# Products of a constant tile in the gaps of the last router stage, ScalarE rectifying all of the first expert unit, and a numbering step moved by one unit

## The chip, the cores and the metric

One core of one Trainium2 chip runs the whole kernel as one launch. The metric is the device time of that launch in microseconds (us); the profile adds one execution in detail. Its engines are called PE (TensorE's products; PEld its weight loads), DVE (VectorE), ACT (ScalarE), POOL (GpSimd) and SP (the engine that issues most DMAs).

## The reference

A block of a transformer with adaptive layer norm: attention, then a mixture of experts in which each token goes to one of eight experts with at most 256 slots each. Here x is 2 x 1024 tokens of 128 features.

```python
h = _layernorm(x) * (1 + ca) + sa
x = x + ga * attention(h)          # 16 heads of 8, causal, layer norm on q and k
h = _layernorm(x) * (1 + cb) + sb
x = x + gb * moe(h)

def moe(xt):                       # T = 2048 tokens, E = 8, F = 512, C = T / E = 256
    probs = softmax(xt @ router_w)
    gate, idx = max(probs), argmax(probs)
    pos = cumsum(one_hot(idx)) - 1             # place in the queue of its expert
    dispatch = one_hot(idx) x one_hot(pos, C)  # a token beyond C gets nothing
    expert_inputs = dispatch.T @ xt
    hidden = relu(expert_inputs @ w1 + b1)
    return combine(hidden @ w2 + b2) * gate
```

## The kernel before

**Attention** runs first. It is cut into units (`TOTAL` of them): PE forms scores into one of three buffers psS (two banks of 512 columns each), ScalarE takes the exponential, POOL masks, PE multiplies by the values into psV. Most of the router's work is done in between, for stages of two or four token tiles.

**The last router stage** (`STAGES - 1`, two tiles of 128 tokens) has no attention beside it. Its loop over `STEPS` (PE's at the end of the main loop, DVE's the same) is a dialogue through psM. After the last unit PE turns the sums of the last round (`to_tokens`, L1483), DVE divides (`divide`, L1023, L1029), and then the steps follow:

- `turn`: PE transposes attn (L1503), DVE copies it to attnT (L1073).
- `project`: PE multiplies by Wo (L1508), DVE adds to xt (L1076), takes statistics, and centres h (L1056).
- `modulate`: DVE alone (L1091). Then `number(0)` gives the numbers of the rows to write back of the first four experts.
- `turn_h`: PE transposes h (L1503), DVE copies. Then PE's `rows_T(0)` and `rows_T(1)` (L1549) transpose the rows of the first two experts, and DVE's `take` (L1168) copies them to xeT.
- `logits`: PE multiplies by router_w (L1513), DVE forms maxima and the one-hot `oh` (L1097 to L1106), ScalarE the exponential. Then PE runs `hidden(0)` (L1562).
- `counts`: PE sums `oh` over the tokens (L1519 to L1527), DVE makes `slot` of it (L1127 to L1138), and POOL scatters the two tiles' rows to DRAM (L568). SP reads them back (L492, dispatched_last) for the second half of the slots.

**The expert units** are 16 (`UNITS`): eight experts for the first 128 slots, then eight for the second 128. In unit n, PE runs `rows_T(n+1)` (a transposition), `hidden(n)` (eight products into psS[n % 2], L1562) and `outputs(n-1)` (eight products into psS[2] or psM, L1615), in that order. ScalarE forms a factor (L745) and rectifies the first half of hidden(n) (L751). DVE runs `number` (only in units 1, 5, 9), `take(n+1)`, rectifies the second half (L1257), `factor(n)` (L1244) and `finish(n-1)` (L1237, L1238). POOL adds unit n's result to the output by an indirect DMA (L608) as soon as `finish(n)` is done.

`rows_T(n)` waits for the numbering of its group of four units (x_i), `outputs(n)` for both halves of the rectification (h_a, h_v), and `outputs(0)` and `outputs(1)` also for all of the router (t_v), since they write the banks that the router uses. `number` of groups 2 and 3 first adds the last tile's rows (`add_last`, L1147), which SP must have read back.

`keep_warm(count, dst)` (L1273) multiplies the constant tile `warmth` (ones, 128 x 512, bf16) by itself. Before the change it runs in the first 35 us only. `read_flag` loads a register from SBUF.

Of the kernel before, what the change touches and what calls it, by code (L numbers as in the profile page):

```python
# [9 lines left out]
ALU = mybir.AluOpType  # L10
ACT = mybir.ActivationFunctionType
AX = mybir.AxisListType

P = 128
# [15 lines left out]
def adaln_block(nc, x, Wk, Wq, Wv, Wo, bo, kln_w, kln_b, qln_w, qln_b,  # L30
# [6 lines left out]
    FC = F // P  # L37
# [4 lines left out]
    SPE = CAP // P  # L42
# [51 lines left out]
    TOTAL = len(WHERE)  # L94
# [11 lines left out]
    def runs(blocks, joins):  # L106

        found = []
        for k in range(len(blocks)):
# [8 lines left out]
    STAGE_ROUND = [2, 4, 6, 7, 8]  # L118
    BATCH = 4
    STEPS = ["turn", "project", "modulate", "turn_h", "logits", "counts"]  # L120
    AT = [(30, 0, "turn"), (32, 0, "project"), (34, 0, "rstd"), (36, 0, "centre"), (38, 0, "modulate"),
          (42, 0, "turn_h"), (46, 0, "logits"), (54, 0, "counts"),
          (78, 1, "turn"), (80, 1, "project"), (82, 1, "rstd"), (86, 1, "centre"), (88, 1, "modulate"),
# [3 lines left out]
          (127, 3, "modulate"), (128, 3, "turn_h"), (130, 3, "logits"), (138, 3, "counts")]  # L127
    ORDER = [(stage, step) for _, stage, step in AT if step not in ("rstd", "centre")] + [(STAGES - 1, step) for step in STEPS]
    ON_PE = [step for step in ORDER if step[1] != "modulate"]
    SIDE = {1: ("rows", 0), 8: ("bias", 0), 10: ("parts", 0), 14: ("parts", 1), 20: ("parts", 2), 24: ("parts", 3),  # L130
            40: ("bias", 1)}
    for n, stage, step in AT:
        SIDE[n] = (stage, step)
# [5 lines left out]
    def steps_before(n):  # L139

        return max([0] + [ORDER.index((stage, step)) + 1 for at, stage, step in AT
                          if at // 2 <= n // 2 and (stage, step) in ON_PE])

    def parts_before(n):

        return sum(k[0] == "parts" for at, k in SIDE.items() if at // 2 <= n // 2)
# [8 lines left out]
    GROUP = E // 2  # L155
# [8 lines left out]
    with ExitStack() as ctx:  # L164
# [3 lines left out]
        def ps(name, shape):  # L168
            return ctx.enter_context(nc.psum_tensor(name, shape, F32))

        def sem(name):
# [3 lines left out]
        psS = [ps(f"psS{i}", [P, 2, 512]) for i in range(NPS)]  # L175
# [40 lines left out]
        b1c = sb("b1c", [P, FC, E])  # L216
# [64 lines left out]
        hid = qkn[:, :, :, :].rearrange("p t a d -> p (t a d)")[:, 0:2 * FC * P].rearrange(  # L281
            "p (b f c) -> p b f c", b=2, f=FC)
# [69 lines left out]
        s_exp = sem("s_exp")  # L352
# [20 lines left out]
        h_mm = sem("h_mm")  # L373
        h_a = sem("h_a")
        h_v = sem("h_v")
        y_mm = sem("y_mm")
# [239 lines left out]
        def _(act):  # L616
# [12 lines left out]
            for t in range(4, NT):  # L629
                ins = nc.scalar.activation(xn[:, t, :], xt[:, t, :], ACT.Identity,  # L630
                                           bias=nw[:, 1, t:t + 1], scale=nw[:, 3, t:t + 1])
# [109 lines left out]
            for n, (half, e) in enumerate(UNITS):  # L741
                act.wait_ge(x_i, n // GROUP + 1)
                if n >= NY:
                    act.wait_ge(y_cp, n - NY + 1)
                nc.scalar.activation(yw[:, n % NY, :], modr[:, 0, 3, :], ACT.Copy,  # L745
                                     scale=xe[:, half, e, D + 1:D + 2]).then_inc(w_a, 1)
                act.wait_ge(h_mm, 2 * n + 1)
                if n >= 2:
                    act.wait_ge(y_mm, n - 1)
                for f in range(2):  # L750
                    ins = nc.scalar.activation(hid[:, n % 2, f, :], psS[n % 2][:, 0, P * f:P * f + P], ACT.Relu,  # L751
                                               bias=b1c[:, f, e:e + 1])
                ins.then_inc(h_a, 1)


# [1 line left out]
        def _(dve):  # L757
            chain = [0]
            V = nc.vector
# [68 lines left out]
            for t in range(4):  # L828
                ins = V.tensor_scalar(xn[:, t, :], xt[:, t, :], mv[:, t, 0:1], nw[:, 3, t:t + 1],
                                      ALU.subtract, ALU.mult)  # L830
# [13 lines left out]
            for a in range(2):  # L844
                ins = V.tensor_copy(wqk[:, a, :].rearrange("k (c r) -> k r c", r=NP),
                                    wcen[:, a, :].rearrange("k (r c) -> k r c", r=NP))
# [364 lines left out]
            wait_for_last = read_flag(dve, late, "late")  # L1211
            for step in STEPS:
                router(STAGES - 1, step)
# [32 lines left out]
                                            op0=ALU.mult, op1=ALU.add))  # L1246

            for n, (half, e) in enumerate(UNITS):
                if n % GROUP == 1 and n // GROUP + 1 < 2 * SPE:
                    number(n // GROUP + 1)  # L1250
                if 2 <= n + 1 < len(UNITS):
                    take(n + 1)
                dve.wait_ge(h_mm, 2 * n + 2)
                if n >= 2:
                    dve.wait_ge(y_mm, n - 1)
                for f in range(2, 4):
                    ins = V.tensor_scalar(hid[:, n % 2, f, :], psS[n % 2][:, 1, P * (f - 2):P * (f - 1)],  # L1257
                                          b1c[:, f, e:e + 1], 0.0, ALU.add, ALU.max)
                ins.then_inc(h_v, 1)
                factor(n)  # L1260
                if n >= 1:
                    finish(n - 1)
# [4 lines left out]
        def _(pe):  # L1267
            T_ = nc.tensor

            def keep_warm(count, dst):  # L1270

                for _ in range(count):
                    T_.matmul(dst, warmth[:, 0:P], warmth[:, :], start=True, stop=True)  # L1273
# [7 lines left out]
            for f in range(FC):  # L1281
                ins = T_.transpose(psM[:, 32 + E * f:32 + E * f + E],
                                   b1r[:, P * f:P * f + P], ident[0:E, 0:E])
# [10 lines left out]
            for t in range(4):  # L1294
                ins = T_.transpose(psN[:, P * t:P * t + P], xn[:, t, :], ident[:, :])
# [3 lines left out]
            for t in range(4):  # L1299
                ins = T_.transpose(psM[:, P * t:P * t + P], xn[:, 4 + t, :], ident[:, :])  # L1300
# [175 lines left out]
            def to_tokens(r, parts, steps):  # L1476
                pe.wait_ge(o_cp, r + 1)
                pe.wait_ge(o_n, r)
                if steps:
                    pe.wait_ge(t_v, steps)  # L1480
                pe.wait_ge(b_v, parts)
                for c in range(4):
                    ins = T_.transpose(psM[:, P * c:P * c + P], ots[:, r % 2, P * c:P * c + P], ident[:, :])  # L1483
                ins.then_inc(o_mm, 1)
# [66 lines left out]
            def hidden(n):  # L1551
                e = UNITS[n][1]
                pe.wait_ge(x_cp, n + 1)
                if n == 0:
                    pe.wait_ge(l_ffn, 64 * E)
                if n < 2:
                    pe.wait_ge(s_exp, TOTAL)
                else:
                    pe.wait_ge(h_a, n - 1)
                    pe.wait_ge(h_v, n - 1)  # L1560
                for f in range(FC):
                    ins = T_.matmul(psS[n % 2][:, f // 2, P * (f % 2):P * (f % 2) + P], w1s[:, e, P * f:P * f + P], xeT[:, n % 2, :],  # L1562
                                    start=True, stop=True)
                    if f % 2:
                        ins.then_inc(h_mm, 1)
# [4 lines left out]
            for n in range(0, TOTAL, 2):  # L1570
                if n + LEAD == FIRST[BATCH]:
                    with pe.If(general != 0):
                        maxima(1)
                for m in (n + LEAD, n + LEAD + 1):
                    if m < TOTAL:
                        scores(m)
                for m in (n, n + 1):
                    values(m)
                for m in (n, n + 1):
                    kind, k = SIDE.get(m, (None, 0))  # L1580
                    if kind == "parts":
                        transpose_parts(k, tokens_before(m))
                    elif kind not in (None, "rows", "bias"):
                        router(kind, k, tokens_before(m))
                for m in (n, n + 1):
                    if m in TOKENS_AT:
                        to_tokens(TOKENS_AT[m], parts_before(m), steps_before(m))
            to_tokens(NR - 1, 4, len(ORDER) - len(STEPS))

            pe.wait_ge(c_f2, 1)  # L1590
            wait_for_last = read_flag(pe, late, "late")
            for step in STEPS:
                router(STAGES - 1, step, NR)
                if step == "turn_h":
                    with pe.If(wait_for_last == 0):
                        rows_T(0)
                        rows_T(1)
                if step == "logits":
                    with pe.If(wait_for_last == 0):
                        hidden(0)  # L1600
# [5 lines left out]
            def outputs(n):  # L1606
                e = UNITS[n][1]
                pe.wait_ge(h_a, n + 1)
                pe.wait_ge(h_v, n + 1)
                if n < 2:  # L1610
                    pe.wait_ge(t_v, len(ORDER))
                else:
                    pe.wait_ge(y_cp, n - 1)
                for f in range(FC):
                    ins = T_.matmul((psN, psM)[n % 2][:, 0:D], hid[:, n % 2, f, :], w2s[:, e, D * f:D * f + D],  # L1615
                                    start=(f == 0), stop=(f == FC - 1))
                ins.then_inc(y_mm, 1)
# [34 lines left out]
```

## Time and profile before

| what | us |
|---|---|
| median of 3 runs | 236.11 |
| lowest, highest | 234.62, 236.47 |
| the profiled execution | 234.84 |
| its span, first to last instruction | 233.1 |

| engine | busy us (share of the span) |
|---|---|
| PE | 202.1 (87%) |
| ACT | 175.1 (75%) |
| DVE | 144.1 (62%) |
| POOL | 114.5 (49%) |

The mean granted clock of TensorE was 0.951. A busy share is a mean over stages with different limits: attention ends near 181 us, the last router stage runs from there to 195, and the expert units fill the rest. Starts in the rows are us from the start of the span.

### The profile page before, as it was taken

The numbers are of one execution on the slowest core, as the hardware profiler recorded it, in microseconds if no ns is written. First come the engines' busy times: TensorE is split into PE (matmuls) and PEld (weight loads), VectorE is DVE, ScalarE is ACT, GpSimd is POOL, SyncE is SP. The second block draws the span as 40 slices with busy tenths as digits, with TensorE's granted clock in tenths as the row PEclk, the third lists the DMA queues.
The fourth block names the chain that finished last, engine by engine and source line by source line (L and its number), as shares of the span: only waits on it lengthen the run. The fifth ranks groups of instructions, "written<-read, shape, count | busy, mean of one in ns | idle before, by whom it ended". The sixth has DMA issues, their size and how long they took to land.

```text
span 233.1 us, 7319 instructions
## 1 busy us (share of the span) xinstructions
PE 202.1 (87%) x2823; PEld 132.3 (57%) x2825; DVE 144.1 (62%) x531; ACT 175.1 (75%) x247; POOL 114.5 (49%) x197
## 2 busy tenths in 40 slices
PE   7897794998989999996999899999989459999960
PEld 2485661455445344422565677577757248999960
DVE  3899997958683973200138756653741577899860
ACT  2657596998989999997999988999989233444420
POOL 7047196677024150565666522743261303777883
PEclk9999798899999999999999999999999956999995
DMA  5870288694246650012221322342230070534332
GB/s 159 203 126 3 68 222 190 203 225 152 93 117 182 181 163 0 4 40 59 70 70 51 122 62 69 104 130 70 72 96 3 23 207 12 122 33 38 32 30 21
DMA packets 28061, 22.30 MB, mean 96 GB/s; under 512 B 2782, under 2 KB 26351, under 8 KB 28020
## 3 DMA queue, kind: packets, MB, share of 16 engines
q1 hardware_dynamic: 25012, 19.22, 31.3%
q0 software_dynamic: 3008, 2.54, 7.0%
q8 instruction: 26, 0.43, 0.8%
q14 instruction: 15, 0.12, 0.2%
HBM read 8.13 MB, written 5.34 MB: 58 GB/s over the span
## 4 chain that ended last, share of the span: by engine, by line
PE 57%; DVE 20%; ACT 9%; issue 5%; DMA 4%; POOL 3%; POOLq 1%; SPq 0%; ACTq 0%; DVEq 0%
PE psV L1469 23%; PE psS L1437 11%; ACT pbuf L731 8%; PE psS L1562 7%; PE psM L1615 3%; PE psS L1615 3%; PE psM L1503 2%; DMA stack<-parts 2%; PE psM L1508 2%; PE psM L1513 2%; DVE bst L779 2%; PE psM L1483 2%; DVE var L866 2%; DMA xt<-in_L_attn_x 2%; POOL parts L561 1%
## 5 line engine op out<-in xcount | busy, mean ns | idle before, releaser
L731 ACT ACTIVATE pbuf<-psS 128x1024 f32<-128x1024 f32 x144 | 134.6, 1069 | 10.5 <-PE psS L1437 8.8
L582 POOL TENSOR_SCALAR_AFFINE_SELECT pbuf<-pbuf 128x256 f32<-128x256 f32 x128 | 53.7, 440 | 70.6 <-ACT pbuf L731 70.0
L1469 PE MATMUL psV<-pbuf,vz 128*18 128x128 f32 (+1 forms) x1760 | 77.4, 310 | 3.0 <-ACT pbuf L731 1.9
L1469 PEld LDWEIGHTS psV<-pbuf,vz 128*18 128x18 f32 x1760 | 45.2, 98 | 26.8 <-issue 16.4
L1437 PE MATMUL psS<-stack 64*128 64x256 bf16 (+3 forms) x480 | 47.9, 297 | 4.9 <-DMA stack<-parts 1.9
L1437 PEld LDWEIGHTS psS<-stack 64*128 64x128 bf16 x480 | 17.0, 94 | 30.8 <-ACT pbuf L731 16.7
L608 POOL DMA_INDIRECT out<-sq,back x16 | 25.0, 1560 | 6.5 <-issue 4.2
L751 ACT ACTIVATE qkn<-psS,b1c 128x128 f32<-128x128 f32 x32 | 10.0, 363 | 16.9 <-PE psS L1562 16.8
L1562 PE MATMUL psS<-xeT,stack 128*128 128x128 f32 x128 | 19.0, 296 | 0.1
L568 POOL DMA_INDIRECT dispatched<-h,slot x14 | 13.8, 987 | 9.4 <-DVE slot L1138 5.7
L1562 PEld LDWEIGHTS psS<-xeT,stack 128*128 128x128 f32 x128 | 17.3, 210 | 0.5 <-DVE xeT L1168 0.5
L1015 DVE COPY ots<-psV 128x512 f32<-128x512 f32 x8 | 5.5, 690 | 19.3 <-PE psV L1469 19.3
L1073 DVE COPY attnT<-psM 128x512 f32<-128x512 f32 (+1 forms) x10 | 5.9, 585 | 10.7 <-PE psM L1503 10.7
L551 POOL TENSOR_SCALAR xn<-xt,mv,nw 128x128 f32<-128x128 f32 x8 | 6.2, 785 | 9.3 <-DVE nw L800 9.3
L1257 DVE TENSOR_SCALAR qkn<-psS,b1c 128x128 f32<-128x128 f32 x32 | 9.7, 345 | 1.2 <-PE psS L1562 0.2
L1307 PE MATMUL psS<-wqk,hT 128*128 128x256 f32 x32 | 9.2, 445 | 0.3 <-ACT hT L646 0.3
L1615 PE MATMUL psS<-stack,qkn 128*128 128x128 f32 x64 | 9.0, 285 | 0.3 <-issue 0.3
L779 DVE BATCH_NORM_STATS2 bst<-xt 128x6 f32<-128x128 f32 x32 | 6.9, 280 | 3.1 <-DMA xt<-in_L_attn_x 2.9
L1615 PEld LDWEIGHTS psS<-stack,qkn 128*128 128x128 f32 x64 | 8.2, 201 | 0.6 <-ACT qkn L751 0.6
L1615 PE MATMUL psM<-stack,qkn 128*128 128x128 f32 x64 | 8.5, 276 | 0.0
L866 DVE TENSOR_REDUCE var<-sq 128x64 f32<-128x512 f32 x8 | 8.2, 1079 | 0.3 <-ACT sq L653 0.3
L1273 PE MATMUL psS<-warmth 128*128 128x512 bf16 x21 | 7.0, 488 | 1.5 <-DVE warmth L804 1.5
(207 smaller groups left out, 264.4 us busy)
## 6 DMA issues: line engine op xcount, KB each, us to landing
stack<-parts SPq DMA_DIRECT2D x44, 128.0 KB, 2.7
stack<-in_L_ffn_w SPq DMA_DIRECT2D x32, 128.0 KB
stack<-spare SPq DMA_DIRECT2D x8, 256.0 KB, 5.9
dispatched<-zeros SPq DMA_DIRECT2D x8, 132.0 KB, 2.2
dispatched_last<-zeros SPq DMA_DIRECT2D x8, 132.0 KB, 3.2
xe<-dispatched SPq DMA_DIRECT2D x4, 264.0 KB, 4.3
xt<-in_L_attn_x SPq DMA_DIRECT2D x2, 512.0 KB, 4.0
out<-xt SPq DMA_DIRECT2D x3, 256.0 KB, 2.5
```

The costliest lines, as they stand in the source:

```text
L568: nc.gpsimd.indirect_dma_start(out=(xl_dram if stage == STAGES - 1 else xs_dram)[:, :], out_offset=bass.IndirectOffsetOnAxis(ap=slot[:, t: ...
L582: ins = nc.gpsimd.affine_select(out=v, in_=v, compare_op=ALU.is_ge, fill=0.0, base=0, pattern=[[0, 2], [1, P]], channel_multiplier=-1)
L608: nc.gpsimd.indirect_dma_start(out=out_rows, out_offset=bass.IndirectOffsetOnAxis(ap=back[:, half, e:e + 1], axis=0), in_=ye[:, n % NY, :] ...
L731: nc.scalar.activation(pbuf[n % NPB][:, :, :], psS[(n + 2) % NPS][:, :, :], ACT.Exp).then_inc(s_exp, 1)
L751: ins = nc.scalar.activation(hid[:, n % 2, f, :], psS[n % 2][:, 0, P * f:P * f + P], ACT.Relu, bias=b1c[:, f, e:e + 1])
L779: ins = V.bn_stats(bst[:, t, :], src(t))
L866: V.tensor_reduce(var[:, n, :].rearrange("p (c h) -> p c h", h=NP), sq[:, n % 2, :].rearrange("p (c s h) -> p c h s", s=HD, h=NP), AX.X, A ...
L1257: ins = V.tensor_scalar(hid[:, n % 2, f, :], psS[n % 2][:, 1, P * (f - 2):P * (f - 1)], b1c[:, f, e:e + 1], 0.0, ALU.add, ALU.max)
L1437: ins = T_.matmul(psS[(n + 2) % NPS][:, g, P * k:P * k + w], stack[b][rows, 1, p, j * P:j * P + P], stack[b][rows, 0, p, i * P:i * P + w], ...
L1469: ins = T_.matmul(psV[r0:r0 + 2 * VW, c[0] * P:(c[0] + len(c)) * P], vz[:, b * NT + j, p // 4, p % 2 * 2 + g, z:z + 2 * VW], src[:, at[0]: ...
L1562: ins = T_.matmul(psS[n % 2][:, f // 2, P * (f % 2):P * (f % 2) + P], w1s[:, e, P * f:P * f + P], xeT[:, n % 2, :], start=True, stop=True)
L1615: ins = T_.matmul((psN, psM)[n % 2][:, 0:D], hid[:, n % 2, f, :], w2s[:, e, D * f:D * f + D], start=(f == 0), stop=(f == FC - 1))
```

## The change

1. `keep_warm` is called in the last router stage: 4 products ahead of `to_tokens` of the last round, then as many as `GAPS` says ahead of each step of PE, in all 26. They go to psS[1], bank 0, and nobody reads them.
2. ScalarE rectifies all four parts of unit 0. DVE leaves unit 0 out, so its counter h_v is one lower from then on.
3. DVE runs `number(1)`, `number(2)`, `number(3)` in units 2, 6, 10 instead of 1, 5, 9.

```diff
--- before.py
+++ after.py
@@ -118,6 +118,7 @@
     STAGE_ROUND = [2, 4, 6, 7, 8]
     BATCH = 4
     STEPS = ["turn", "project", "modulate", "turn_h", "logits", "counts"]
+    GAPS = {"turn": 6, "project": 2, "modulate": 0, "turn_h": 11, "logits": 0, "counts": 3}
     AT = [(30, 0, "turn"), (32, 0, "project"), (34, 0, "rstd"), (36, 0, "centre"), (38, 0, "modulate"),
           (42, 0, "turn_h"), (46, 0, "logits"), (54, 0, "counts"),
           (78, 1, "turn"), (80, 1, "project"), (82, 1, "rstd"), (86, 1, "centre"), (88, 1, "modulate"),
@@ -747,9 +748,11 @@
                 act.wait_ge(h_mm, 2 * n + 1)
                 if n >= 2:
                     act.wait_ge(y_mm, n - 1)
-                for f in range(2):
-                    ins = nc.scalar.activation(hid[:, n % 2, f, :], psS[n % 2][:, 0, P * f:P * f + P], ACT.Relu,
-                                               bias=b1c[:, f, e:e + 1])
+                if n == 0:
+                    act.wait_ge(h_mm, 2)
+                for f in range(FC if n == 0 else 2):
+                    ins = nc.scalar.activation(hid[:, n % 2, f, :], psS[n % 2][:, f // 2, P * (f % 2):P * (f % 2) + P],
+                                               ACT.Relu, bias=b1c[:, f, e:e + 1])
                 ins.then_inc(h_a, 1)
 
 
@@ -1246,17 +1249,18 @@
                                             op0=ALU.mult, op1=ALU.add))
 
             for n, (half, e) in enumerate(UNITS):
-                if n % GROUP == 1 and n // GROUP + 1 < 2 * SPE:
+                if n % GROUP == 2 and n // GROUP + 1 < 2 * SPE:
                     number(n // GROUP + 1)
                 if 2 <= n + 1 < len(UNITS):
                     take(n + 1)
-                dve.wait_ge(h_mm, 2 * n + 2)
-                if n >= 2:
-                    dve.wait_ge(y_mm, n - 1)
-                for f in range(2, 4):
-                    ins = V.tensor_scalar(hid[:, n % 2, f, :], psS[n % 2][:, 1, P * (f - 2):P * (f - 1)],
-                                          b1c[:, f, e:e + 1], 0.0, ALU.add, ALU.max)
-                ins.then_inc(h_v, 1)
+                if n:
+                    dve.wait_ge(h_mm, 2 * n + 2)
+                    if n >= 2:
+                        dve.wait_ge(y_mm, n - 1)
+                    for f in range(2, 4):
+                        ins = V.tensor_scalar(hid[:, n % 2, f, :], psS[n % 2][:, 1, P * (f - 2):P * (f - 1)],
+                                              b1c[:, f, e:e + 1], 0.0, ALU.add, ALU.max)
+                    ins.then_inc(h_v, 1)
                 factor(n)
                 if n >= 1:
                     finish(n - 1)
@@ -1557,7 +1561,8 @@
                     pe.wait_ge(s_exp, TOTAL)
                 else:
                     pe.wait_ge(h_a, n - 1)
-                    pe.wait_ge(h_v, n - 1)
+                    if n > 2:
+                        pe.wait_ge(h_v, n - 2)
                 for f in range(FC):
                     ins = T_.matmul(psS[n % 2][:, f // 2, P * (f % 2):P * (f % 2) + P], w1s[:, e, P * f:P * f + P], xeT[:, n % 2, :],
                                     start=True, stop=True)
@@ -1585,11 +1590,14 @@
                 for m in (n, n + 1):
                     if m in TOKENS_AT:
                         to_tokens(TOKENS_AT[m], parts_before(m), steps_before(m))
+            pe.wait_ge(s_exp, TOTAL)
+            keep_warm(4, psS[1][:, 0, :])
             to_tokens(NR - 1, 4, len(ORDER) - len(STEPS))
 
             pe.wait_ge(c_f2, 1)
             wait_for_last = read_flag(pe, late, "late")
             for step in STEPS:
+                keep_warm(GAPS[step], psS[1][:, 0, :])
                 router(STAGES - 1, step, NR)
                 if step == "turn_h":
                     with pe.If(wait_for_last == 0):
@@ -1606,7 +1614,8 @@
             def outputs(n):
                 e = UNITS[n][1]
                 pe.wait_ge(h_a, n + 1)
-                pe.wait_ge(h_v, n + 1)
+                if n:
+                    pe.wait_ge(h_v, n)
                 if n < 2:
                     pe.wait_ge(t_v, len(ORDER))
                 else:
```

The waits for h_v follow from the second part (`hidden(n)` now waits for n - 2 of them, from unit 3 on).

## Rows read from the trace of the kernel before

**Rows 1.** Chain that ended last, in order of time: start us, us, what.

```profile
195.67 1.56 PE psS L1615 x8
...
197.34 0.89 PE psS L1562 x8
...
218.67 0.11 PE psV L1549
...
226.15 1.55 POOL out L608
```

**Rows 2.** Timeline of PE, last router stage: start us, us, instructions, idle before.

```profile
182.36 0.66 PE L1483 MATMUL psM<-ident,ots 128*128 128x128 f32 x4 [0.93 <-DVE ots L1015]
...
184.47 0.41 PE L1503 MATMUL psM<-ident,attn 128*128 128x128 f32 x2 [1.46 <-DVE attn L1029]
...
185.45 0.68 PE L1508 MATMUL psM<-wog,attnT 128*128 128x128 f32 x4 [0.56 <-issue]
...
189.11 0.66 PE L1503 MATMUL psM<-ident,h 128*128 128x128 f32 x2 [2.98 <-DVE h L1091]
...
190.38 0.99 PE L1513 MATMUL psM<-rw,attnT 128*128 128x8 f32 x4 [0.18 <-DVE attnT L1073]
...
191.22 2.05 PE L1562 MATMUL psS<-xeT,stack 128*128 128x128 f32 x8
```

**Rows 3.** Timeline of PE, other stretches, at a granted clock of 1.00.

```profile
10.38 0.66 PE L1295 MATMUL psS<-ident,xn 128*128 128x128 f32 x4 [0.76 <-DVE xn L829]
...
17.59 1.67 PE L1273 MATMUL psM<-warmth 128*128 128x512 bf16 x7
...
172.17 0.61 PE L1513 MATMUL psM<-rw,attnT 128*128 128x8 f32 x4
...
208.82 1.06 PE L1562 MATMUL psS<-xeT,stack 128*128 128x128 f32 x8
```

**Rows 4.** Windows: stretch, length, busy of PE, PEld, DVE, ACT, POOL, clock, DMA.

```profile
9.00:12.00 3.00, 1.90 (x11) 0.94 (x9) 2.90 (x16) 2.51 (x6) 0.00 (x0) 1.00 1.11 249
...
183.00:186.30 3.30, 1.11 (x7) 0.72 (x6) 1.79 (x11) 0.00 (x0) 1.45 (x2) 1.00 0.11 38
...
186.40:196.50 10.10, 6.89 (x32) 6.19 (x33) 7.17 (x38) 4.12 (x11) 0.83 (x1) 0.50 0.47 122
...
216.00:220.00 4.00, 4.00 (x38) 4.00 (x38) 3.53 (x15) 2.04 (x8) 3.39 (x3) 1.00 0.38 33
```

**Rows 5.** Timeline of POOL's scatters, and DVE's last step of unit 8.

```profile
195.66 1.01 POOL L568 DMA_INDIRECT dispatched_last<-h,slot  x1 [10.92 <-DVE slot L1138]
...
198.88 1.70 POOL L608 DMA_INDIRECT out<-sq,back  x1 [0.82 <-issue]
...
213.90 0.29 DVE L1238 TENSOR_TENSOR sq<-sq,gsign 128x128 f32<-128x128 f32 x1
...
215.03 1.56 POOL L608 DMA_INDIRECT out<-sq,back  x1 [0.79 <-DVE sq L1238]
...
228.00 1.54 POOL L608 DMA_INDIRECT out<-sq,back  x1 [0.31 <-issue]
```

**Rows 6.** Line 1273 alone: durations in ns, min/median/max.

```profile
L1273 PE MATMUL psM<-warmth x13: 379/379/379, 17.6 to 34.1; 128*128 128x512 bf16 x13
```

**Rows 7.** Timeline of DVE and ACT, logits and counts of the last stage.

```profile
191.41 0.17 DVE L1097 TENSOR_REDUCE ro<-psM 128x2 f32<-128x16 f32 x1 [0.78 <-PE psM L1513]
...
192.24 0.17 DVE L1106 TENSOR_TENSOR oh<-desc,ro 128x16 bf16<-128x16 f32 x1
...
192.46 0.62 ACT L751 ACTIVATE qkn<-psS,b1c 128x128 f32<-128x128 f32 x2
...
193.38 0.17 DVE L1127 TENSOR_REDUCE ro<-rt 128x2 f32<-128x16 f32 x1 [0.96 <-PE psM L1527]
...
194.72 0.17 DVE L1138 TENSOR_SCALAR slot<-ro 128x2 uint32<-128x2 f32 x1
...
194.96 0.61 DVE L1257 TENSOR_SCALAR qkn<-psS,b1c 128x128 f32<-128x128 f32 x2
```

## Prediction

> **What bounds the kernel now.** I read the chain of waits first, from its end backwards. Its last link is the return scatter on POOL and its landing [rows 1]; before that it is PE from one expert unit to the next: eight products into psS in 0.89 us, eight into psM or psS in 0.89, and a transposition of 0.11, so 1.89 us for each unit [rows 1]. The first units stand out: the same eight products of `outputs(0)` take 1.56 us on the chain [rows 1] and those of `hidden(0)` 2.05 instead of 1.06 [rows 2, 3]. The windows view says why: the granted clock is 1.00 up to 186.3, 0.50 (1.2 of 2.4 GHz) from 186.4 to 196.5, and 1.00 again behind it, as from 216 to 220 [rows 4]. Ahead of the fall PE was busy for only 1.11 us of 3.3 [rows 4], because the last router stage is a dialogue: VectorE works, PE answers with two to four products. The idle spells ahead of PE's four answers are 0.93, 1.46, 0.56 and 2.98 us [rows 2].
>
> The last view is POOL's timeline. Its return scatters follow each other at 1.85 us (228.00 comes seven after 215.03: 12.97/7) [rows 5]. That is hardly quicker than PE's 1.89, so POOL never catches up after a late one. The one at 215.03 had waited for VectorE (idle 0.79 ahead of it, where the others have 0.30) [rows 5]: VectorE ended the result of unit 8 at 213.90 + 0.29 = 214.19 [rows 5], after `number(3)`, and POOL started 0.84 later. From there POOL's pace sets the end: 228.00, its 1.54, its landing. The first starts 0.82 behind the router's scatters at 198.88 [rows 5].
>
> **The change, part by part.** All sums are made against the profiled execution: 234.84 us, a span of 233.1 with 1.7 around it. It lies 1.27 under the median of the runs shown, 236.11.
>
> *Products of the constant tile (26).* At full clock seven of them take 1.67 us from the first start to the last end [rows 3]. A single one lasts 0.38 [rows 6], so six spacings fill 1.29: 0.215 us each. The covers, at full clock: 4 x 0.215 = 0.86 against the idle 0.93; 6 = 1.29 against 1.46; 2 = 0.43 against 0.56; 11 = 2.37 against 2.98 [rows 2]. All four fit, so they cost nothing; without that cover each costs its 0.215, and at the half clock about 0.43, so that the eleven would end (4.7 - 2.98) = 1.7 us after their gap. The three ahead of `counts` have no idle row, they are costed below. psS[1] is free: the first four wait for the last exponential, which `hidden(0)` had to wait for anyway.
>
> *Does the clock hold?* From 183 to 186.3 PE would be busy for 1.11 plus eight products of 0.215, some 2.8 us, and then without a pause to about 188.4. The nearest row in which it held is 9 to 12 us: 1.90 busy of 3.00 at 1.00 [rows 4], with eight transpositions in it, four of them the 0.66 us at 10.38 [rows 3]. I take it as held.
>
> The Trainium skill (TensorE: Matmul & The Clock Gate, Part 4, PE-mode transpose) speaks against it: a transposition, it says, does not count as busy for the clock the way another product does. By that rule the spell behind the eleven products, which holds only six transpositions and four products of 8 columns, would be the weak place. No row before shows such a spell alone.
>
> *What the stage gains at full clock*, step by step:
> - Transposing h: 0.66 becomes 0.41, as the same two tiles took it at 184.47 [rows 2]. -0.25.
> - Logits: 0.99 becomes 0.61 [rows 2, 3]. -0.38, together -0.63. VectorE's `logits` work starts at 190.78 instead of 191.41, and `oh` is done at 192.24 + 0.17 - 0.63 = 191.78 [rows 7].
> - `hidden(0)` then starts near 190.6 and takes 8 x 0.111 = 0.89 of PE's time (0.89 on the chain [rows 1]): free at 191.5. Before, it ran to 193.27, and `counts` stood behind it although `oh` was there at 192.41: 193.38 [rows 7] was late by PE alone.
> - The three products: 191.5 + 0.65 = 192.15. `counts` could have begun at 191.83, so they cost 0.3 here; they are the one place where dummies lie on the path. The counts land at about 192.4, VectorE begins at 192.42 instead of 193.38: -0.96. So `slot` is done at 194.72 + 0.17 - 0.96 = 193.93 [rows 7].
>
> *ScalarE rectifies all of unit 0.* Before, `outputs(0)` waited for VectorE's half: 194.96 + 0.61 = 195.57, and started at 195.67 [rows 1, 7]. Now it waits for `slot` (as before, but that had been there for 0.7 us) and for four instructions of ScalarE; behind it on PE stand `rows_T(3)` and `hidden(2)`, so all later units start with it. Two took 0.62 us [rows 7], so four take at most 1.24. They start when `hidden(0)` is done, at 191.7, and end by 193.0: 0.9 us before `slot`. Their cover is VectorE's chain of the counts; without it the two that are new would cost their 0.62. `outputs(0)` starts at 194.03: -1.64.
> - `outputs(0)` itself: 1.56 becomes 0.89 + its drain, in all 1.06 [rows 1, 3]. -0.5, so `hidden(2)` starts 2.1 us earlier (195.2 instead of 197.34 [rows 1]).
>
> *The numbering moved by one unit.* VectorE's work is the same, one unit later. Queued behind `number(1)` on VectorE are now `take(3)` and the rectification of unit 2 instead of 1; the numbering ends near 196.5, and PE asks for it at 196.8 (`rows_T(4)`). `number(2)` and `number(3)` end about 1.89 later than before and PE reaches the transpositions that need them (8 and 12) in the same tenth of a microsecond: from 0 to 0.1 each. They delay the results of units 5 and 9 instead of 4 and 8, so the decisive scatter is the tenth: 214.19 + 1.89 - 2.1 + 0.84 = 214.8, then six at 1.85 instead of seven: 225.9 instead of 228.00. The move is worth nothing (+0.04) by itself, but the load of the last tile's rows gets one unit of slack, which it needs when all else is 2 us earlier. If it were late, the unit behind it would be late by at most what it was moved, 1.9.
>
> *POOL.* The router's last scatters follow `slot`: 194.7 instead of 195.66, the second ends 2.3 later (1.01 + 0.30 + 1.01 [rows 5]), at 197.0. The first return scatter can follow at 197.3 to 197.9 (0.30 or 0.82 behind), the first two spacings are 2.0 and 1.9 at the length of 1.70 that it has there [rows 5], the other thirteen 1.85: the last one starts at 225.3 to 225.9 by POOL alone. So POOL allows a gain of 2.1 to 2.7 and no more.
>
> **Sum:** -0.96 (stage) - 0.68 (rectification off VectorE) - 0.5 (`outputs(0)` at full clock) = -2.1 us, 0.0 to 0.2 less for the numbering. The profiled execution would be 232.8. For the median I take more: the runs of before spread by 1.85 us, and a low stretch that begins elsewhere in another run costs another amount; with the stretch gone its part of the spread goes too. I put that at 0.5 of the 1.27 (choice between 0 and 1.27). 236.11 - 2.1 - 0.5 = **233.5**. This range for the likeliest case: 232.5 to 234.8.
>
> **Rivals.**
> 1. *The clock falls all the same, between 188 and 193.* `hidden(0)` is slow again, three products take 1.3 before the counts, the rectification still saves 0.65, `outputs(0)` at full clock perhaps 0.5: between -0.5 and +0.2 against before. Time 235.8. For it: only transpositions and narrow products lie there. Against it: 9 to 12 us [rows 4]. The rule on transpositions of the Trainium skill (TensorE: Matmul & The Clock Gate, PE-mode transpose) would lead to this case.
> 2. *A new bound eats half.* VectorE (units 0 to 2 close together, factor, take, rectify, number in one row) or POOL's first scatters, the first of which are the long ones, or late rows of the last tile: -1.0. Time 235.1. Against: VectorE was busy for 3.53 of 4.00 us where two units run [rows 4], so it has some 0.2 to spare in each.
> 3. *Slower: the clock falls at 186.3 in spite of the eight products*, and the eleven run at the half rate in front of the transposition of h: +1.7, then the three +1.3 at most, less 1.15 for rectification and a clock back before `outputs(0)`: +0.5 to +1.9. Time 237.3. It decides once the eleven take over 2.98 us together, that is above 0.27 each. Against: PE would be busy for most of the time before.
>
> **How the numbers follow.** Forecast 0.70, rival 1 0.11, rival 2 0.12, rival 3 0.07. One per cent (2.36 us) is about what a measurement of this kernel can tell from no change. The forecast lies across that line: -2.1 alone is within it, with the spread's part beyond it; I give 0.47 of its 0.70 to faster. Faster 0.48, within 1% 0.45, slower 0.07. The range reaches up to rivals 1 and 2 and down to POOL's limit with the whole 1.27 off: 232.2 to 236.0.
>
> **What would show it.** Granted clock of 1.00 from 180 to 225. `hidden(0)` in 1.06, the transposition of h still at 189.1 (later: rival 3). VectorE's first counts instruction near 192.4. `outputs(0)` near 194.0, ahead of VectorE's first rectification. POOL's last scatter near 225.9, with the tenth at 214.8 as the last that waited for VectorE. A clock of 0.50 anywhere behind 183, or spacings over 2 us among the first scatters, would make it wrong.

## The result and the profile after

The changed kernel takes 233.4 us (median of 20 runs, 232.13 to 236.42), the kernel before 236.34 (20 runs, 234.62 to 238.24). The ratio is 0.9889, with a 95% interval of 0.9865 to 0.9914: faster by 1.1%, about 2.6 us. The ratio leaves out runs over 1.5% above the fastest of their kernel, the medians don't, so dividing the medians gives a lower one, 0.9876.

The profiled execution of after took 233.86 us (span 232.0), only 1.0 less than that of before. The two differ ahead of the change: VectorE's last copy of the sums (`copy_sums`, the line ots<-psV) starts at 182.59 after and at 181.62 before. I therefore count from that copy, in all kernels, and subtract 0.97 where I compare with the rows of before. From it to the start of the last return scatter it is 46.38 us before (228.00 [rows 5] less 181.62) and 44.45 after: **-1.93 us**.

The windows view of after; the last three numbers are the clock, DMA share and GB/s:

```profile
184.00:187.30 3.30, 3.01 (x16) 1.49 (x15) 1.82 (x11) 0.00 (x0) 1.42 (x2) 1.00 0.11 38
187.40:197.50 10.10, 8.79 (x63) 6.51 (x62) 8.05 (x41) 5.27 (x16) 1.49 (x2) 1.00 0.48 126
24.90:28.20 3.30, 3.30 (x12) 3.03 (x13) 3.20 (x7) 1.93 (x3) 0.00 (x0) 0.50 0.24 59
38.50:45.30 6.80, 5.88 (x53) 2.15 (x54) 4.73 (x18) 6.04 (x8) 4.07 (x10) 0.50 0.72 216
```

Where PE was busy for 1.11 of 3.3 us [rows 4] it is now busy for 3.01, and the ten microseconds behind run at 2.4 GHz instead of 1.2. The other two low stretches lie in the first 46 us, where the change does nothing; from 226 us on the clock is low once more, but PE's last product has ended by then.

PE's timeline of after, last router stage:

```profile
182.34 1.04 PE L1277 MATMUL psS<-warmth 128*128 128x512 bf16 x4
183.34 0.66 PE L1487 MATMUL psM<-ident,ots 128*128 128x128 f32 x4
183.83 1.46 PE L1277 MATMUL psS<-warmth 128*128 128x512 bf16 x6
185.44 0.41 PE L1507 MATMUL psM<-ident,attn 128*128 128x128 f32 x2 [0.16 <-DVE attn L1032]
...
186.94 2.54 PE L1277 MATMUL psS<-warmth 128*128 128x512 bf16 x11
190.08 0.41 PE L1507 MATMUL psM<-ident,h 128*128 128x128 f32 x2 [0.61 <-DVE h L1094]
...
191.10 0.58 PE L1517 MATMUL psM<-rw,attnT 128*128 128x8 f32 x4
191.54 1.14 PE L1567 MATMUL psS<-xeT,stack 128*128 128x128 f32 x8
192.51 0.81 PE L1277 MATMUL psS<-warmth 128*128 128x512 bf16 x3
...
195.07 1.13 PE L1624 MATMUL psS<-stack,qkn 128*128 128x128 f32 x8 [0.53 <-DVE slot L1141]
```

The idle 1.46 and 2.98 of [rows 2] are down to 0.16 and 0.61, and no step is later for it. `hidden(0)` takes 1.14 instead of 2.05. `outputs(0)` now waits for `slot`, where it used to wait for VectorE's rectification.

VectorE and ScalarE in the counts (their rows of before are [rows 7]):

```profile
192.77 1.14 ACT L754 ACTIVATE qkn<-psS,b1c 128x128 f32<-128x128 f32 x4
...
193.42 0.17 DVE L1130 TENSOR_REDUCE ro<-rt 128x2 f32<-128x16 f32 x1 [0.69 <-PE psM L1531]
...
194.76 0.17 DVE L1141 TENSOR_SCALAR slot<-ro 128x2 uint32<-128x2 f32 x1
```

ScalarE's four rectifications end at 193.91, 1.0 us ahead of `slot` (194.93).

POOL's return scatters of after (the fifth, sixth, tenth and last of 16):

```profile
205.71 1.55 POOL L609 DMA_INDIRECT out<-sq,back  x1 [0.30 <-DVE back L1164]
208.04 1.55 POOL L609 DMA_INDIRECT out<-sq,back  x1 [0.78 <-DVE sq L1241]
...
215.93 1.55 POOL L609 DMA_INDIRECT out<-sq,back  x1 [0.79 <-DVE sq L1241]
...
227.04 1.54 POOL L609 DMA_INDIRECT out<-sq,back  x1 [0.30 <-issue]
```

The last scatter that waited for VectorE is the tenth instead of the ninth; the rest follow at POOL's own 1.85 us ((227.04 - 215.93) / 6).

### The profile page after: what moved, and what is told of

The parts are those of the page before. It is cut to its first block, busy times and chain, and to the rows that moved or that the text cites. A ratio compares the mean times of both kernels' runs of the same rounds, so it can differ in the third digit from the quotient of the medians.

```text
span 232.0 us, 7373 instructions
## 1 busy us (share of the span) xinstructions
PE 205.4 (89%) x2851; PEld 132.6 (57%) x2851; DVE 143.1 (62%) x529; ACT 175.7 (76%) x249; POOL 114.0 (49%) x197
## 4 chain that ended last, share of the span: by engine, by line
PE 56%; DVE 18%; ACT 9%; DMA 6%; issue 4%; POOL 3%; POOLq 1%; SPq 0%; ACTq 0%; DVEq 0%
PE psV L1473 23%; PE psS L1441 11%; ACT pbuf L732 8%; PE psS L1567 6%; PE psS L1624 3%; PE psM L1624 3%; DMA stack<-parts 2%; PE psM L1507 2%; PE psM L1517 2%; DVE bst L782 2%; DVE var L869 2%; PE psM L1512 2%; DMA xt<-in_L_attn_x 2%; PE psM L1487 2%; DMA xe<-dispatched 1%
## 5 line engine op out<-in xcount | busy, mean ns | idle before, releaser
L1441 PE MATMUL psS<-stack 64*128 64x256 bf16 (+3 forms) x480 | 48.4, 300 | 4.8 <-DMA stack<-parts 2.2
L754 ACT ACTIVATE qkn<-psS,b1c 128x128 f32<-128x128 f32 x34 | 10.5, 364 | 15.1 <-PE psS L1567 15.0
L1567 PE MATMUL psS<-xeT,stack 128*128 128x128 f32 x128 | 17.3, 278 | 0.0
L1567 PEld LDWEIGHTS psS<-xeT,stack 128*128 128x128 f32 x128 | 15.5, 192 | 0.2
L1277 PE MATMUL psS<-warmth 128*128 128x512 bf16 x47 | 12.8, 414 | 1.5 <-DVE warmth L807 1.5
L1261 DVE TENSOR_SCALAR qkn<-psS,b1c 128x128 f32<-128x128 f32 x30 | 9.1, 344 | 0.8 <-PE psS L1567 0.2
L1624 PE MATMUL psS<-stack,qkn 128*128 128x128 f32 x64 | 8.5, 276 | 0.5 <-DVE slot L1141 0.5
L1311 PE MATMUL psS<-wqk,hT 128*128 128x256 f32 x32 | 8.2, 410 | 0.3 <-ACT hT L647 0.3
L1277 PEld LDWEIGHTS psS<-warmth 128*128 128x128 bf16 x47 | 4.6, 105 | 6.5 <-issue 2.0
```

The lines of the kernel that those rows point to most:

```text
L1441: ins = T_.matmul(psS[(n + 2) % NPS][:, g, P * k:P * k + w], stack[b][rows, 1, p, j * P:j * P + P], stack[b][rows, 0, p, i * P:i * P + w], ...
```

## The experiments

The table gives the stage from VectorE's last copy of the sums. "Counts end" is the end of VectorE's `slot` instruction, "outputs(0)" its first product. Medians and ratios are of interleaved runs beside the kernel before, whose median was 235.2 to 235.5 beside the experiments (236.34 beside the changed kernel), so compare kernels by their ratios.

| kernel | turn of h | counts end | outputs(0) | last scatter | median | ratio (95%) |
|---|---|---|---|---|---|---|
| before | 7.49 | 13.27 | 14.05 | 46.38 | 236.34 | 1 |
| changed | 7.49 | 12.34 | 12.48 | 44.45 | 233.40 | 0.9889 (0.9865 to 0.9914) |
| e1 products alone | 7.49 | 12.34 | 13.12 | 45.04 | 233.51 | 0.9940 (0.9907 to 0.9973) |
| e2 without products | 7.48 | 13.26 | 13.52 | 46.22 | 235.82 | 1.0006 (0.9967 to 1.0044) |
| e3 none at counts | 7.48 | 11.99 | 12.14 | 44.12 | 232.54 | 0.9898 (0.9844 to 0.9951) |
| e4 numbering as before | 7.50 | 12.34 | 12.49 | 44.38 | 233.78 | 0.9919 (0.9882 to 0.9956) |
| e5 none at turn_h | 7.49 | 13.98 | 14.13 | 46.10 | 235.66 | 1.0032 (0.9993 to 1.0070) |
| e6 ScalarE for 0, 6, 10 | 7.49 | 12.46 | 12.60 | 44.32 | 233.19 | 0.9927 (0.9892 to 0.9961) |
| e7 two early gaps | 7.48 | 12.32 | 12.47 | 44.44 | 236.02 | 1.0004 (0.9960 to 1.0048) |
| e8 e3 + e6 + e7 | 7.49 | 11.99 | 12.14 | 43.85 | 235.61 | 1.0009 (0.9968 to 1.0050) |
| e9 22 at turn_h | 9.09 | 13.91 | 14.06 | 46.03 | 234.04 | 0.9972 (0.9945 to 0.9998) |
| e10 the eleven alone | 8.40 | 12.90 | 13.05 | 45.01 | 234.19 | 0.9929 (0.9882 to 0.9976) |
| e11 e3 + e6 | 7.48 | 11.99 | 12.13 | 43.86 | 232.23 | 0.9874 (0.9826 to 0.9922) |
| e12 as e7, 8 columns | 7.48 | 12.33 | 12.47 | 44.46 | 235.80 | 0.9998 (0.9956 to 1.0041) |

The table's four times come from one profiled execution of each kernel. The stage repeats to 0.02 us where nothing in it differs (changed, e7, e12: 44.45, 44.44, 44.46), but its counts can also end 0.12 us later for a cause outside the edits (e6, below), so I read differences from about 0.1 us up. It tells apart what the medians can't: those carry 3 to 4 us of spread from elsewhere.

VectorE's copies of the sums, seven ahead of the last stage's one, say where in attention the 14 executions differ. From the first copy to the third it is 36.56 to 36.59 us in all of them, from the fourth to the last 69.38 to 69.42. The first starts anywhere from 48.33 to 51.29 us, and from the third to the fourth it takes 25.56 to 29.31 us. So the profiled executions differ in these two places and in the stage.

**The parts one by one.** e1 is the kernel before with the 26 products. e2 is the changed kernel without them, and this is its edit:

```diff
-            pe.wait_ge(s_exp, TOTAL)
-            keep_warm(4, psS[1][:, 0, :])
             to_tokens(NR - 1, 4, len(ORDER) - len(STEPS))
...
-                keep_warm(GAPS[step], psS[1][:, 0, :])
                 router(STAGES - 1, step, NR)
```

> The kernel before with the 26 products of the constant tile alone: rectification and numbering stay as they were. My theory (clock and rectification add up, both on the path): against before -0.96 us for the stage and -0.5 for outputs(0) at full clock, together -1.5 us; outputs(0) starts about 0.65 us behind slot, because it waits for VectorE's half. Rival (the rectification on ScalarE is worth nothing, since VectorE or POOL gives it back later): the same gain as the whole change, about -2.0 us in the profiled stage. Rival (the products delay the router's steps by standing ahead of them on PE): no gain.

> The whole change without the 26 products. My theory: the granted clock is 0.50 from some 5 us behind the last exponential to about 196.5 again; outputs(0) starts 0.6 us earlier than before but then runs wholly at the half rate (1.8 us), so hidden(2) comes only 0.45 us earlier: -0.4 us. Rival (the rectification is what helps, the clock hardly): -1.5 us or more.

e1 gives -1.34 us and e2 -0.16: together 1.50, while the whole gives 1.93. The 0.43 that is missing is an interaction, and its place is visible: in e2 ScalarE brings `outputs(0)` forward by 0.53 (14.05 to 13.52), but it then runs wholly at the half rate.

PE's timeline of e2, `outputs(0)`; before the change it took 1.56 [rows 1], since the clock rose during it:

```profile
197.95 1.91 PE L1621 MATMUL psS<-stack,qkn 128*128 128x128 f32 x8
```

So the rectification on ScalarE, with the numbering moved, is worth 0.59 us with the clock (45.04 to 44.45) and 0.16 without it; with the clock and the numbering left alone it is 0.66 (45.04 to e4's 44.38). e1 is 0.16 short of the 1.5 that I expected, e2 is 0.24 short of its 0.4.

**The three products at counts.** `GAPS = {..., "counts": 0}`.

> The whole change with GAPS['counts'] = 0. My theory: the clock stays at 1.00 all the same, PE is free for the counts about 0.65 us earlier and VectorE's one-hot is the last input, so slot and outputs(0) come 0.3 us earlier: -0.3 us against the changed kernel, -2.3 in the stage against before. Rival (these three are needed): the clock falls between 193 and 197 and the units behind run at the half rate, +0.5 us or more against the changed kernel. Rival (POOL sets the end): slot earlier also moves POOL's first scatter, so this one gives -0.3 as well; it differs only if the last scatter that waited for VectorE is no longer the tenth.

-0.33 us in the stage: `slot` is 0.35 earlier, and the clock stays at 1.00. VectorE waits 0.35 for the counts instead of 0.69:

```profile
191.71 0.17 DVE L1130 TENSOR_REDUCE ro<-rt 128x2 f32<-128x16 f32 x1 [0.35 <-PE psM L1531]
```

These three stood on the path and held nothing.

**The numbering.** `if n % GROUP == 1 and ...` again.

> The whole change, but the numbering again in units 1, 5, 9. My theory: the move is worth next to nothing: 0.0 +- 0.2 us; the decisive scatter is the ninth again. SP reads the last tile's rows back about 1 us earlier than before, VectorE asks for them 2 us earlier, so the wait ahead of the addition becomes 0 to 0.4 us, and that alone would cost as much. Rival (the move is needed, the rows come late): VectorE waits 1 us or more in unit 5 and the end is later by 0.5 to 1 us.

The stage is 0.07 us shorter than with the move: the move is worth nothing, or costs that much. The last scatter that waited is the ninth again, and VectorE doesn't wait ahead of the addition of the last tile's rows (at 202.13), so they are not late without it either.

**The eleven.** `"turn_h": 0` (e5), `"turn_h": 22` (e9), and only the eleven (e10: the 4 and the entries 6, 2 and 3 are gone).

> The whole change with GAPS['turn_h'] = 0, so that PE is idle for 3 us ahead of the transposition of h. I count from VectorE's last copy of the sums to the start of the last return scatter: 46.38 us in the kernel before, 44.45 in the changed one. My theory (the clock needs PE at work in this gap, it is the largest): the granted clock falls to 0.50 between 187 and 191 and comes back by 197, so most of the gain by the clock goes: 45.4 to 46.2. Rival (the twelve small products around the other gaps are enough): 44.45 again, and the eleven are idle work.

> The whole change with 22 products ahead of the transposition of h instead of 11. I count from VectorE's last copy of the sums to the start of the last return scatter: 46.38 us before, 44.45 with the change. My theory (each product costs 0.215 us once it has no idle time of PE to lie in): 22 x 0.215 = 4.73 against a gap of 2.98, so the transposition comes 1.65 to 1.75 us later and so does the end: 46.1 to 46.2. Rival (something else is late there by as much, the read back of the dispatched rows for instance, so that PE has more room): 45.0 or less.

> The whole change with only the 11 products ahead of turn_h (no 4, 6, 2 and 3). My theory (the clock fell behind a stretch in which PE was busy for 1.1 of 3.3 us, and the twelve early products are what mends that): the clock still falls between 185 and 190, the eleven then run at the half rate in front of the transposition of h and the stage takes 46 to 48 us, more than before the change. Rival (the one big gap is all that matters): clock 1.00 and 44.1, as without the products at counts.

e5 loses 1.65 of the 1.93 us. The windows of e5:

```profile
188.00:191.80 3.80, 1.01 (x6) 0.61 (x6) 3.35 (x17) 1.78 (x3) 0.00 (x0) 1.00 0.80 197
191.90:195.20 3.30, 3.30 (x14) 2.63 (x15) 0.94 (x6) 1.26 (x5) 0.00 (x0) 0.50 0.47 138
195.40:200.00 4.60, 3.97 (x37) 3.81 (x36) 3.97 (x21) 2.30 (x8) 1.81 (x2) 1.00 0.03 10
```

The twelve small ones carry the clock over to 191.8; then, behind the gap, it falls in the worst place: `hidden(0)`, the counts and `hidden(1)` lie in the low stretch.

e9 prices a product without cover: the turn of h is 1.60 late (9.09 less 7.49), 0.05 under the 1.65 to 1.75 expected, and the stage is 1.58 longer (46.03 less 44.45). PE's timeline of e9, the 22 without a pause up to the turn of h:

```profile
186.26 4.91 PE L1277 MATMUL psS<-warmth 128*128 128x512 bf16 x22
...
191.00 0.38 PE L1507 MATMUL psM<-ident,h 128*128 128x128 f32 x2
```

e10 came out between the two theories. The windows of e10:

```profile
183.20:186.40 3.20, 1.42 (x8) 1.04 (x10) 1.75 (x11) 0.00 (x0) 1.12 (x2) 1.00 0.12 39
186.50:189.90 3.40, 3.40 (x9) 1.27 (x8) 2.50 (x13) 1.78 (x3) 0.00 (x0) 0.50 0.87 223
190.00:196.00 6.00, 5.02 (x42) 4.43 (x41) 4.44 (x23) 2.74 (x10) 0.82 (x1) 1.00 0.26 74
```

The clock does fall at 186.5 and the eleven run at the half rate in front of the turn of h, as I expected. But PE is busy with them for 3.40 of 3.40 us and the clock is back at 190.0, so the turn of h is 0.91 us late (8.40 less 7.49) and not 1.7, and `hidden(0)` is at full clock again. The stage is 1.37 under the kernel before, where I had said it would be over it.

**ScalarE in units 6 and 10 too.**

```diff
-                if n == 0:
-                    act.wait_ge(h_mm, 2)
-                for f in range(FC if n == 0 else 2):
+                if n in WHOLE:                    # (0, 6, 10)
+                    act.wait_ge(h_mm, 2 * n + 2)
+                for f in range(FC if n in WHOLE else 2):
...
```

> The whole change, and ScalarE rectifies all of units 6 and 10 too, those in which VectorE numbers. My theory (behind the stage it is VectorE's numbering that holds up results 5 and 9, and POOL never makes up for it): VectorE has 0.5 us less in these units, POOL no longer waits for results 5 and 9 (spacings of 1.85 all through instead of 2.33 twice), and the last scatter starts earlier by 0.7 to 0.95 us: 43.5 to 43.8 from the last copy of the sums to the last scatter, against 44.45. Rival (PE sets the end by itself): PE saves at most its two delays of 0.16, so -0.3. Rival (ScalarE becomes late with four rectifications): 44.45 or more.

-0.13 us: my theory (0.7 to 0.95 us) fell, and the rival "PE sets the end by itself" is right. The edit is worth more than the 0.13, since e6's counts ended 0.12 late, ahead of anything that it changes. VectorE had waited longer there for rows that SP reads back (the changed kernel, then e6):

```profile
190.22 0.17 DVE L1161 TENSOR_SCALAR none<-xe 128x4 f32<-128x4 f32 x1 [0.29 <-DMA xe<-dispatched]
191.34 0.17 DVE L1166 TENSOR_SCALAR none<-xe 128x4 f32<-128x4 f32 x1 [0.43 <-DMA xe<-dispatched]
```

From the end of the counts to the last scatter it is 32.11 us in the changed kernel and 31.86 in e6: -0.25, within the -0.3 that the rival allows. POOL's wait ahead of the sixth scatter is gone and that ahead of the tenth is smaller, but behind it POOL no longer runs at its own 1.85 us. It follows PE at 1.89 to 1.91 (here the tenth, eleventh and twelfth; the first spacing is 218.37 less 216.46 = 1.91):

```profile
216.46 1.54 POOL L614 DMA_INDIRECT out<-sq,back  x1 [0.60 <-issue]
218.37 1.55 POOL L614 DMA_INDIRECT out<-sq,back  x1 [0.36 <-issue]
220.26 1.54 POOL L614 DMA_INDIRECT out<-sq,back  x1 [0.35 <-issue]
```

Behind a result that it had to wait for, POOL starts 0.84 us after VectorE ends it. In e6 that is so from the seventh scatter to the fourteenth, but for 0.01; in the changed kernel POOL starts the twelfth to the fifteenth 1.17 to 1.26 us behind their results. So there POOL runs only 0.3 to 0.4 us later than PE's results alone would have it, and taking a wait out of POOL's chain shows PE's. e11 has e6 and e3 together:

> The whole change without the three products at counts, and ScalarE rectifying all of units 0, 6 and 10. What the two gave alone, in the stage: -0.33 and -0.13. If they add up: 44.0 us from VectorE's last copy of the sums to the last return scatter. If POOL's own chain were already the limit: 44.1. The median cannot tell these from the changed kernel's; I expect 0.3 to 0.5 us under it.

43.86 us: -0.59 against the changed kernel, 0.13 more than the sum of both. From the end of the counts it is 31.87, where e3 has 32.13: -0.26, as in e6. So the two add up, and the 0.13 is e6's late counts. Its median (232.23; 6 runs, 231.93 to 233.24) and its ratio (0.9874) are the lowest of all; by the intervals it beats the kernel before, and can't be told from the changed one.

**The early gaps.** Eight more products ahead of `turn_qk(1)` and of the first scores (e7), the same with 8 columns (e12), and e7 with e3 and e6 (e8).

```diff
             project_qk(psS[0][:, 0, :], 0).then_inc(q_mm, 1)
+            keep_warm(8, psV[:, :])
             pe.wait_ge(q_n, 4)
...
                 if n == 0:
                     pe.wait_ge(v_cp, 4)
+                    keep_warm(8, psS[2][:, 0, :])
```

> The whole change, and 8 more products of the constant tile in each of PE's two idle gaps near 23 and 36 us (2.1 and 1.9 us before the change), ahead of the second half of the transpositions of q and k and ahead of the first scores. My theory (what is left of the spread of the runs, 232.1 to 236.4, comes from low stretches of the clock that begin in these gaps, and the late stage's part has gone with the change): the granted clock stays at 1.00 from 23 to 35, the median falls by 0.5 to 1.5 us, and the spread is under 2 us. Rival (the spread comes from DMA landing times): median and spread as in the changed kernel.

> As e7_products_in_two_early_gaps (which was slower than the changed kernel, with no low stretch of the clock before 107 us), but the 16 early products have 8 columns instead of 512, so the instructions are as many and the work is next to nothing. In e7 PE paused for 2.96 us near 107, at the branch around the second pass of the maxima, ahead of scores; in the kernels without early products it pauses for 1.65 to 1.96 us, ahead of the values. Theory A (the place of the instructions in PE's program sets that pause): 2.9 us again, ahead of scores, and slower than the changed kernel. Theory B (the pause is longer because PE came there 1 us earlier, with its clock high): 1.7 to 2.0 us as in the changed kernel, and its time.

> The whole change with no products at counts, ScalarE rectifying all of units 0, 6 and 10, and the products in the two early gaps. My theory (the three add up, as they act on the counts, on results 5 and 9 and on the early clock): 43.2 to 43.5 us from the last copy of the sums to the last scatter, and a median of 0.3 + 0.7 + 1.0 = 2.0 us under the changed kernel's. Rival (POOL's own chain is the floor: first scatter 0.3 us behind the router's two, then 15 spacings of 1.85 to 1.90): the stage gives no more than 43.0, whatever PE does.

In e7 the clock did hold from 22 to 60 us, and still it is no faster than the kernel before (1.0004, where the changed kernel has 0.9889), with a wider spread (233.2 to 240.4): I was wrong on both. The stage is as in the changed kernel (44.44), so the loss lies ahead of it. The windows of e7, then PE's timeline of e7 and of e12 near 109, then of e3, which is like the changed kernel there:

```profile
22.00:35.00 13.00, 11.86 (x63) 7.70 (x62) 12.21 (x20) 10.41 (x20) 6.72 (x7) 1.00 0.47 130
35.00:60.00 25.00, 21.34 (x322) 10.53 (x324) 20.04 (x47) 22.54 (x27) 16.01 (x36) 1.00 0.75 190
...
108.50:111.00 2.50, 2.49 (x26) 1.14 (x26) 0.00 (x0) 1.47 (x2) 0.41 (x1) 0.53 0.15 43
```

```profile
108.51 0.93 PE L1443 MATMUL psS<-stack 64*128 64x512 bf16 x6 [2.96 <-issue]
```

```profile
110.04 1.04 PE L1443 MATMUL psS<-stack 64*128 64x512 bf16 x6 [2.90 <-issue]
```

```profile
109.19 1.06 PE L1473 MATMUL psV<-pbuf,vz 128*18 128x256 f32 x20 [1.65 <-ACT pbuf L732]
```

Near 106 us PE's program has a branch around the second `maxima`, whose body is not run. The trace has the branch instruction itself (PEldq is PE's sequencer; durations in ns, then the start in us), here of the changed kernel, e7 and e12:

```profile
L1577 PEldq COMPARE_BRANCH  x1: 322/322/322, 106.7 to 106.7; - x1
L1579 PEldq COMPARE_BRANCH  x1: 3826/3826/3826, 104.5 to 104.5; - x1
L1579 PEldq COMPARE_BRANCH  x1: 3766/3766/3766, 106.1 to 106.1; - x1
```

It takes 0.32 to 0.44 us in the eleven kernels without early products, before among them, and 3.73 to 3.83 in the three that have them (e7, e8, e12). In those three PE stands still for 2.86 to 2.96 us until it is over, ahead of the next scores, ScalarE starves for 2.2, and the clock falls (0.53 in e7's row). The eleven pause in another place, for 1.38 (e9) to 1.96 us: behind the first scores that follow the branch and ahead of the values, when the branch is over. What holds PE there was not shown; the expectation of e12 takes the two for one pause.

e12 tells the two theories apart: its products are next to no work and its early clock did fall (0.86 on the mean from 35 to 60 us, 1.00 in e7), and branch and pause are as in e7. So it is the presence of 16 more instructions ahead in PE's program, theory A, and neither their work nor the earlier arrival. Only 16 were tried: whether their number counts or where they move the branch to was not shown, nor what the branch does in 3.8 us.

The price is read from the third copy of the sums to the fourth:

| kernel | third to fourth copy, us |
|---|---|
| nine without early products | 25.56 to 26.12 |
| e2, e6, without early products | 27.65, 27.53 |
| e7, e8, e12 | 28.40, 29.27, 29.31 |

In e2 and e6 the branch is short, but the clock was at 0.50 for 3.4 us behind the usual pause: that alone costs about 1.5 us. The slow branch with its low clock costs 2.3 to 3.8. Against it, e7 and e8 gain ahead of the first copy (48.33 and 48.45 us, the others 49.32 to 51.29), so in the profiled executions e7 ends as the changed kernel does (233.98 and 233.86). The profiled one is e7's second fastest of 12; why most of its runs are slower than that no trace shows.

e8, for which I had expected 43.2 to 43.5 us and 2.0 off the changed kernel's median, has e11's stage (43.85) and loses it in the same place.

## Why the prediction was right, and where not

Its steps, on the time scale of before (after less 0.97):

| step | predicted | measured |
|---|---|---|
| turn of h | 189.1 | 189.11 |
| VectorE's logits start | 190.78 | 190.75 |
| one-hot done | 191.78 | 191.75 |
| VectorE's counts start | 192.42 | 192.45 |
| `slot` done | 193.93 | 193.96 |
| `outputs(0)` starts | 194.03 | 194.10 |
| tenth scatter | 214.8 | 214.96 |
| last scatter | 225.9 | 226.07 |
| stage | -2.1 | -1.93 |
| median | 233.5 | 233.4 |

- **The clock holds.** Right (1.00 from 184 to 197.5). The rule of the Trainium skill that speaks against it (TensorE: Matmul & The Clock Gate, PE-mode transpose) pointed to the spell behind the eleven; the clock held through it. I had counted six transpositions and four narrow products there; the rows have four transpositions, two of h and one for each of `rows_T(0)` and `rows_T(1)`. The trace doesn't show that transpositions count in full, only that this spell did no harm behind the eleven.
- **Four of the five groups of products cost nothing, the fifth 0.3.** Right to 0.05: e3 gives 0.33 back, and e9 confirms 0.215 for one without cover.
- **ScalarE ends 0.9 us ahead of `slot`.** 1.0 was measured.
- **The numbering is worth nothing.** Right: the sum had +0.04 us for the move, and by e4 it costs 0.07.
- **POOL allows 2.1 to 2.7.** Too tight: the first return scatter started at 197.29 (before's scale) with spacings of 1.87 and 1.90 behind it, and thirteen more at 1.85 would have ended at 225.1, a gain of 2.9. What set the end was the wait of the tenth, as the other half of the sum has it. There 0.17 us were missed: `outputs(0)` came 0.07 late, and the tenth scatter lost another tenth.
- **The term that failed is the 0.5 for the median.** I had said that the spread's part of this stage goes with the low stretch. The spread didn't shrink: 20 runs of before lie within 3.6 us, 20 of after within 4.3. In after the runs fall in two groups by their mean clock: 14 runs at 0.976 to 0.979 with 232.1 to 234.0 us, and 6 at 0.963 to 0.965 with 233.9 to 236.4. The sum of the stage (1.93) and the measured 2.6 (2.0 to 3.2 by the interval) differ by 0.7, which no run here explains. It is no more than this comparison scatters by: e5's ratio makes it 0.75 us slower than before, its stage 0.28 faster, while e1, e3 and e4 agree to 0.2. The median came out right in part by that luck.
- **Rival 3** (the eleven at the half rate) is what e10 has, without the three at counts. It isn't slower than before. I had priced all eleven at the half rate (1.7 us late) and `hidden(0)` behind them as slow. But they were 0.91 late, and the clock was back for `hidden(0)`, behind 3.40 us in which PE was never idle.

## What to carry to other kernels

Work with no use in an engine's idle gaps pays when the gaps lower a clock that the path behind them needs; count each group against its gap in the trace, and take out the ones that stand ahead of a step whose inputs are there already (here three of 26 cost 0.33 us). A change of one part can be worth several times more once another is made (0.16 and 0.59 us here), so two parts must be tried apart and together. And where a second chain would end only 0.3 to 0.4 us earlier than the one that sets the end, relieving the first gives at most that much (0.25 us here). Last, an edit can cost far from where it stands: products in the first 40 us went with a slow branch some 70 us later, so compare the whole timeline and not only the edited stretch.

## What the runs showed of the hardware that was not expected

- A branch around a body that isn't run takes PE's sequencer 0.32 to 0.44 us in eleven kernels and 3.7 to 3.8 us in the three that have sixteen more products ahead of it in the program, even products of 8 columns (e12). The branch around the first `maxima`, near 31 us, takes 3.8 to 4.5 us in all fourteen. e7, e8 and e12 come out slower than the changed kernel by about 1% (ratios 1.0004, 1.0009 and 0.9998 against 0.9889).
- A scatter of POOL starts 0.3 us behind the last one if its input is there, but 0.84 behind its input if POOL has to wait for it (215.93 against 215.09 in after). So an input that comes just as POOL ends the scatter before costs it 0.5 us of waiting.
- The clock came back behind low stretches in which PE was busy all the while, with products at the half rate (3.30 of 3.30 us in e5, 3.40 of 3.40 in e10), while before the change it stayed low through 10.1 us in which PE was busy for 6.89 [rows 4].
